# Eight row tiles of the first layer turned on VectorE and moved by DMA, half of the moves issued by SyncE and half by ScalarE

### What does this kernel compute?

```python
deg = jnp.maximum((adj != 0).astype(jnp.float32).sum(-1), 1.0)
# layer 0
dis = (adj.sum(axis=1) + 1e-8) ** (-0.5)
h = (dis[:, None] * adj * dis[None, :]) @ x
x = _layernorm(x + (h @ W.T + b))
# layer 1
scores = (x @ W_Q) @ (x @ W_K).T * adj / sqrt(512)
x = _layernorm(x + softmax(scores, axis=1) @ (x @ W_V))
# layer 2
a = (x @ Wq.T + bq) @ (x @ Wk.T + bk).T / sqrt(512) + adj + adj
x = _layernorm(x + softmax(a) @ (x @ Wv.T + bv))
# layer 3
dinv = rsqrt(deg)
pooled = (dinv * (adj + eye) * dinv) @ x + x
x = _layernorm(x + relu(pooled @ W + b))
```

### What does the change do?

The row tiles 5, 7, ..., 19 of layer 0 (eight of 22) are no longer turned by TensorE. VectorE flips them, SyncE issues the eight moves of half 0 and ScalarE the eight moves of half 1, and the parts are taken from `columns` in two halves. SyncE's list in layer 0 is put in another order: the load of tile t+3 now stands behind `store_turned(0, t - 1, ...)`. The places in `blocks` and `columns` that layer 0 used for returning x tiles and for split weights are now taken from `qT` (a ring of two in place of five) and `w16`.

```diff
+FLIPPED_FIRST = tuple(range(5, TILES - 1, 2))
...
-            return X_RING // 2 if l == 1 else X_RING
+            return 2 if l == 1 else X_RING
...
+            if l == 1:
+                return qT[:, r, :, :, :].rearrange("p h k n -> p (h k n)").bitcast(F32)
...
-        unit_halves = columns_flat[:, 0:KD * D].bitcast(F16).rearrange("p (h n) -> p h n", h=2)
-        first_halves = w16[:, :, :, :].rearrange("p h k n -> p h (k n)")
+        unit_halves = w16[:, :, :, :].rearrange("p h k n -> p h (k n)")
...
 def body(t, s, l=l):                                  # SyncE
-                    if l == 0 and t < 2:
+                    if l == 0 and not last:
                         if first:
                             for pair in range(2):
                                 load(0, pair + 2, pair)
...
                             fetch_turned(1, t - 2)
                         if not first:
                             store_turned(0, t - 1, 1 - s)
-                        if not is_tail(t) and not first:
+                        if t + 2 in FLIPPED_FIRST:
+                            load(0, t + 3, 1 - s)
+                            move(0, t + 2, s)
                             keep(t + 1, 1 - s)
+                        elif not is_tail(t) and not first:
+                            keep(t + 1, 1 - s)
+                            if t + 3 < TILES:
+                                load(0, t + 3, 1 - s)
...
 def aggregate(t, s, l=l):                             # TensorE
-                    if is_attention[l] and not is_end(t):
+                    if is_attention[l] and not is_end(t) or l == 0 and t in FLIPPED_FIRST:
                         for h in range(2):
                             pe.wait_ge(half_lo[h], inner(l, t) + 1)
...
-                            if not is_tail(t):
+                            if not is_tail(t) and t + 1 not in FLIPPED_FIRST:
                                 turn_group(t + 1, 1 - s, g)
...
+                def second_moves(t):                  # ScalarE
+
+                    act.wait_ge(flipped, inner(0, t) + 1)
+                    at_least(act, half_lo[1], inner(0, t))
+                    for i in (2, 3):
+                        for g in range(GROUPS):
+                            act.dma_start(columns[g * SQ:(g + 1) * SQ, i, :, :],
+                                          blocks[i * SQ:(i + 1) * SQ, g, :, :]).then_inc(moved[1], 16)
...
-                    if l == 0 and not is_tail(t):
+                    if l == 0 and t + 1 in FLIPPED_FIRST:
+                        split_hi_of(t + 1, 1 - s)
+                    elif l == 0 and not is_tail(t):
                         copy_tail(t + 1, 1 - s)
                         for g in range(CHUNKS):
                             hi_of_group(t + 1, 1 - s, g)
...
+                    if l == 0 and t + 2 in FLIPPED_FIRST:
+                        second_moves(t + 2)
...
 def rows(t, s, l=l):                                  # VectorE
                     for g in range(CHUNKS):
-                        if l == 0 and not is_tail(t):
+                        if l == 0 and t + 2 in FLIPPED_FIRST and g == 4:
+                            flip(0, t + 2, s)
+                        if l == 0 and t + 1 in FLIPPED_FIRST:
+                            if g in (0, 2):
+                                split_lo_of(t + 1, 1 - s, (g // 2,))
+                        elif l == 0 and not is_tail(t):
                             lo_of_group(t + 1, 1 - s, g)
                         if not first:
                             if g == 1:
                                 update(t - 1, 1 - s)
                             if g == 3:
                                 normalise(t - 1, 1 - s)
                             if g == 4 and l == 0:
                                 flip_x(t - 1, 1 - s)
```

More of the change, by code:

```diff
@@ L283, in group_bank @@
         def group_bank(l, t, s, g):
-            return turn_bank[(nth_group(l, t, g) if l == 0 and isinstance(t, int) and t < 2 else s * CHUNKS + g) % 4]
+            return turn_bank[(nth_group(0, t, g) if l == 0 else s * CHUNKS + g) % 4]
         w_in = {i: sem(f"w_in{i}") for i in (WK1, WQ2, WK2, WV2, W0, WQ1)}
@@ L392, in graph_layers, with inner_before, turned_before @@
         INNER = TILES - 2
+        FLIPS = len(FLIPPED_FIRST)
+        def inner_before(l):
+            return FLIPS + (l - 1) * INNER
         def inner(l, t):
-            return (l - 1) * INNER + t - 1
+            return FLIPPED_FIRST.index(t) if l == 0 else inner_before(l) + t - 1
+        def turned_before(t):
+            return len([i for i in range(t) if i not in FLIPPED_FIRST])
         def ends_before(l, t):
-            return TILES * min(l, 1) + 2 * max(l - 1, 0) + (t if l == 0 else t // (TILES - 1))
+            return turned_before(t) if l == 0 else turned_before(TILES) + 2 * (l - 1) + t // (TILES - 1)
         PAIR = [(0, 0), (0, 1), (0, 2), (1, 0), (0, 3), (1, 1), (0, 4), (1, 2), (0, 5), (1, 3), (1, 4), (1, 5)]
@@ L499, in load @@
                     else:
-                        sp.wait_ge(flipped, (l - 1) * INNER)
-                elif l == 0 or isinstance(t, int) and t == 2:
+                        sp.wait_ge(flipped, inner_before(l))
+                elif l == 0 and t - 2 not in FLIPPED_FIRST or isinstance(t, int) and t == 2:
                     sp.wait_ge(group_turned, groups_of(l, t - 2))
@@ L513, in move @@
                     sp.sem_inc(flip_due, 1)
-                for h in range(2):
+                for h in range(2 if l else 1):
                     at_least(sp, half_lo[h], n)
@@ L539, in fetch_turned @@
                     for h in range(2):
-                        sp.wait_ge((moved if t < X_RING // 2 else half_lo)[h], (l - 1) * INNER * (MOVED if t < X_RING // 2 else 1))
+                        sp.wait_ge((moved if t < X_RING // 2 else half_lo)[h], inner_before(l) * (MOVED if t < X_RING // 2 else 1))
                 sp.dma_start(x_arrival_slot(l, t), xt_dram[l - 1, t]).then_inc(x_back[t % x_ring(l)], 16)
             def keep(t, s):
-                sp.wait_ge(group_lo, groups_of(0, t))
+                if t in FLIPPED_FIRST:
+                    for h in range(2):
+                        sp.wait_ge(half_lo[h], inner(0, t) + 1)
+                else:
+                    sp.wait_ge(group_lo, groups_of(0, t))
                 if not isinstance(t, int):
@@ L777, in project @@
                             if l == 1:
-                                pe.wait_ge(group_lo, CHUNKS * TILES)
+                                pe.wait_ge(group_lo, CHUNKS * ends_before(1, 0))
                             else:
@@ L878, in aggregate @@
                         if l == 0:
-                            if not is_tail(t):
+                            if not is_tail(t) and t + 1 not in FLIPPED_FIRST:
                                 turn_group(t + 1, 1 - s, g)
-                            pe.wait_ge(group_lo, CHUNKS * t + g + 1)
+                            if t not in FLIPPED_FIRST:
+                                pe.wait_ge(group_lo, nth_group(0, t, g) + 1)
                         if is_attention[l]:
@@ L977, in _ @@
                     act.wait_ge(scales_set, 1)
-                    nc.scalar.activation(first_halves[:, 0, :], slot(W0T), ACT.Copy, scale=early_scale[:, 0:1]).then_inc(split_hi, 1)
+                    nc.scalar.activation(unit_halves[:, 0, :], slot(W0T), ACT.Copy, scale=early_scale[:, 0:1]).then_inc(split_hi, 1)
                 elif o < 3:
@@ L1018, in split_hi_of @@
                         act.wait_ge(kept[1], 16 * TILES // 2)
+                    if l == 0:
+                        act.wait_ge(kept[s], per_slot(0, t, s) - 16)
                     for h in range(2):
                         act.wait_ge(moved[h], (inner(l, t) + 1) * MOVED)
-                        nc.scalar.activation(half_of_pT(s, h), columns[:, 2 * h:2 * h + 2, :, :], ACT.Copy, scale=2.0 ** P_BITS)\
+                        nc.scalar.activation(half_of_pT(s, h), columns[:, 2 * h:2 * h + 2, :, :], ACT.Copy,
+                                             scale=2.0 ** P_BITS if l else ascale[:, 0:1])\
                             .then_inc(half_hi[h], 1)
+                def second_moves(t):
[5 more added lines that the diff above has]
+                                          blocks[i * SQ:(i + 1) * SQ, g, :, :]).then_inc(moved[1], 16)
                 def copy_tail(t, s, l=l):
@@ L1212, in _ @@
             dve.wait_ge(split_hi, 1)
-            nc.vector.scalar_tensor_tensor(first_halves[:, 1, :], slot(W0T), early_scale[:, 0:1], first_halves[:, 0, :],
+            nc.vector.scalar_tensor_tensor(unit_halves[:, 1, :], slot(W0T), early_scale[:, 0:1], unit_halves[:, 0, :],
                                            ALU.mult, ALU.subtract).then_inc(split_lo, 1)
@@ L1270, in flip @@
                 n = inner(l, t)
-                dve.wait_ge(exps_done, (l - 1) * TILES + t + 1)
+                if l:
+                    dve.wait_ge(exps_done, (l - 1) * TILES + t + 1)
```

(8 more changed lines are left out.)

### What does the profiler show before the change?

How to read it: one execution, slowest core, us unless ns; L and a number is a source line. 1 busy time by engine, 2 the same in 40 slices (tenths; PEclk the granted TensorE clock), 3 DMA queues, 4 the chain that set the end, 5 groups by cost and what they waited for, 6 DMA issues and landing times.

```text
span 2314.9 us, 33774 instructions
## 1 busy us (share of the span) xinstructions
PE 2263.3 (98%) x12815; PEld 1154.1 (50%) x12815; DVE 1419.9 (61%) x2670; ACT 560.8 (24%) x743; POOL 162.5 (7%) x292
## 2 busy tenths in 40 slices
PE   7989999999999999999999999999999999999997
PEld 4545555545555555554554555555555554444443
DVE  5885666554666766677675566666666667333333
ACT  3872333221222122221233222122221224100000
POOL 0001111110000000000000000000000000011111
PEclk9999999999999999999999999999999999999999
DMA  9747877860344444433453144444433446133342
GB/s 371 286 175 266 292 263 274 295 209 1 103 125 126 125 116 125 123 111 112 120 162 106 36 130 125 126 117 124 124 109 112 119 107 197 42 138 134 134 147 93
DMA packets 121453, 347.16 MB, mean 150 GB/s; under 512 B 22078, under 2 KB 55870, under 8 KB 103202
## 3 DMA queue, kind: packets, MB, share of 16 engines
q1 hardware_dynamic: 107026, 298.03, 40.1%
q0 software_dynamic: 14336, 47.89, 6.1%
HBM read 209.67 MB, written 78.49 MB: 124 GB/s over the span
## 4 chain that ended last, share of the span: by engine, by line
PE 86%; DVE 4%; SPq 3%; issue 3%; ACT 2%; DMA 2%; POOL 0%; DVEq 0%; ACTq 0%; POOLq 0%
PE bank L898 46%; PE bank L815 23%; PE bank L786 8%; PE bank L800 5%; PE bank L836 2%; SPq L520 2%; PE bank L852 1%; ACT junk L958 1%; DMA m<-in_L_gnn_Wv 1%; DVE cmax L1400 1%; PE bank L727 1%; ACT arow L1061 0%; DMA pT<-in_adj 0%; DVE pT L1340 0%; DVE deg L1191 0%
## 5 line engine op out<-in xcount | busy, mean ns | idle before, releaser
L898 PE MATMUL bank<-v,pT 128*128 128x512 f16 x5248 | 1163.3, 380 | 5.7 <-DMA pT<-turned_adjacency 2.7
L898 PEld LDWEIGHTS bank<-v,pT 128*128 128x128 f16 x5248 | 512.2, 98 | 592.8 <-issue 12.6
L815 PE MATMUL bank<-xT,qT 128*128 128x512 f16 (+1 forms) x3168 | 617.4, 354 | 0.5 <-DVE qT L1377 0.5
L815 PEld LDWEIGHTS bank<-xT,qT 128*128 128x128 f16 x3168 | 293.3, 98 | 312.2 <-DVE qT L1377 1.0
L1021 ACT ACTIVATE pT<-columns 128x1408 f16<-128x1408 f32 x80 | 110.2, 1377 | 561.2 <-DMA columns<-blocks 561.2
L786 PE MATMUL bank<-w,xT 128*128 128x512 f16 x1056 | 231.7, 379 | 2.5 <-ACT v L1004 1.7
L1061 ACT ACTIVATE arow<-arow,negmax,const 128x2708 f32<-128x2708 f32 x44 | 116.3, 2643 | 371.9 <-DVE negmax L1418 196.7
L1275 DVE STREAM_TRANSPOSE blocks<-arow 128x2688 f32<-128x2688 f32 x40 | 119.1, 2978 | 120.2 <-ACT arow L1061 120.2
L786 PEld LDWEIGHTS bank<-w,xT 128*128 128x128 f16 x1056 | 102.3, 98 | 128.3 <-issue 8.3
L1400 DVE TENSOR_REDUCE cmax<-arow 128x1 f32<-128x512 f32 (+1 forms) x264 | 158.9, 615 | 2.5
L1353 DVE SCALAR_TENSOR_TENSOR pT<-bank,ascale,pT 128x512 f16<-128x512 f32 x132 | 87.9, 679 | 96.2 <-ACT pT L1043 95.6
(11 more groups left out here) (188 smaller groups left out, 1325.0 us busy)
## 6 DMA issues: line engine op xcount, KB each, us to landing
arow<-in_adj SPq DMA_DIRECT2D x67, 1354.0 KB, 6.4
columns<-blocks SPq DMA_DIRECT2D x640, 88.0 KB, 2.1
turned_adjacency<-pT SPq DMA_DIRECT2D x22, 1376.0 KB, 6.2
pT<-turned_adjacency SPq DMA_DIRECT2D x22, 1376.0 KB, 5.8
x_rows<-xn POOLq DMA_DIRECT2D x66, 256.0 KB, 2.4
x_turned<-xt SPq DMA_DIRECT2D x264, 64.0 KB, 4.6
xr<-x_rows POOLq DMA_DIRECT2D x66, 256.0 KB, 3.1
blocks<-x_turned SPq DMA_DIRECT2D x46, 256.0 KB, 6.4
```

The source lines that it names most:

```text
L815: last = nc.tensor.matmul(b[:, 0:w], qT[:, s, qh, k, :], xT[:, xh, k, 512 * c:512 * c + w], start=(n == 0), stop=(n == 3 * KD - 1))
L898: last = nc.tensor.matmul(out_bank[s][:, :], pT[:, s, ph * TILES + k, :], v16[:, k, vh, :], start=(k == 0 and ph + vh == 0), stop=(k == TI ...
```

### How fast was the old version?

| what | value |
|---|---|
| time, median of 3 runs | 2317.12 us (2312.85 to 2317.84) |
| profiled execution: its time, its span | 2316.43 us, 2314.9 us |
| PE, DVE, ACT busy share of the span | 98%, 61%, 24% |
| stretch 300 to 340 us (layer 0): PE busy, DVE busy, ACT busy | 40.00, 27.84, 13.16 us of 40 |
| same stretch: granted TensorE clock, DMA share, rate | 1.00, 0.91, 322 GB/s |
| stretch 260 to 300 us: DMA share, rate | 0.79, 286 GB/s |
| `arow<-in_adj`, 260 to 400 us: size, issue to landing, median | 1354 KB, 9.7 us |
| `columns<-blocks`, whole span: size, issue to landing, median | 88 KB, 2.1 us |
| VectorE's five operations of an `update` (321.08 to 323.63 us) | 2.55 us |
| an issue of `arow<-in_adj` on SyncE's queue | 0.44 us |
| span of layer 0's `turn_group` transposes on PE | 138.4 to 493.4 us, 484 of them |

### What was expected?

TensorE, never idle, sets layer 0's pace, but each flipped tile's chain would outlast its work: eight pairs at 1.6 to 4 us, mostly near 2.8, cost 22 us, giving 2339 us, range 2306 to 2362.

### What happened to the run time?

The kernel now needs 3.7% more time.

| kernel | median | range | ratio to before (95% interval) |
|---|---|---|---|
| before | 2314.92 us | 2312.85 to 2317.84 | |
| after | 2401.55 us | 2399.5 to 2403.95 | 1.0373 (1.0359 to 1.0386) |

The change makes the kernel 86.6 us slower. The forecast had the direction, at 2339 us, but the time lies far above its range. The profiled execution has a span of 2400.0 us, against 2314.9 us before.

What follows compares the result with a forecast made beforehand.

Steps and rivals of the forecast that it cites:

- The saving of about 20 us in transposes: TensorE, layer 0: dropping a flipped tile's 22 transposes of 0.12 us saves about 2.5 us, eight times: 20 us.
- The mechanism: Layer 0: serial chain from flip to last low part ends at S+34.0, TensorE's two aggregations at S+29.9; it waits 4 us.
- the length of the pair of tiles: Layer 0: a pair takes 34 us in place of 32.4, 36 with load delays; eight pairs cost 22 us.
- SyncE released: SyncE, standing in store_turned, is freed near S+17.2, after flip, tail squares, two delayed group parts and x flip.
- the issues: SyncE's queue after release: eight moves issued at 0.59 us each, after four stores and a load of 0.44.
- The start of the flip: VectorE: normalise ends at 327.61, S+11.6, S being the aggregation's start near 316.0; then the flip of 2.98 us.
- The delay of its load: The next load, now behind keep and store_turned, may delay the flip; the pair then takes 36 us.
- The landing of the last move at 2.1 us: SyncE's last move lands 2.1 us after the issues, at S+26.3, more if the load's 1354 KB are in front.
- the stores: SyncE issues four stores in 1.78 us after its release from store_turned, before the load and the moves.
- The low parts with the update between, 7.75 us: After landing: high part 1.38 us, low half 1.9, update 2.55, other low half 1.9, ending at S+34.0.
- is earlier and does not matter: ScalarE's half of the moves comes earlier than SyncE's and adds nothing to the chain.
- The strongest way to the other side: Moves land earlier, low halves ready by S+30, nearly all 20 us kept: 2298 us; chance of faster by over 0.2% 0.15.

### Why the forecast had the direction and missed the size

The main cause: in layer 0 a flipped tile hangs on one serial chain: VectorE's normalise and flip, SyncE's stores, load and moves, their landing, high part, low part, update, low part. The end of that chain releases both the next row's load and TensorE's restart, on which the next flip waits, so it closes on itself, in 40.3 to 47.8 us, where TensorE needs some 30 us for the two tiles in it and took 32.4 before. TensorE waits 89.1 us in eight waits, restarts at half its clock (about 17 us) and saves 20.4 us of transposes, which makes 86 of the measured 86.6 us (2314.92 to 2401.55 us), within some 4 us. That it is mostly the order and less the bytes was shown by runs: with SyncE's eight moves put ahead of its stores and its load, and nothing else changed, the kernel took 2358.39 us, half of the loss; with the next row's load put early as well, 2345.4 us; with nine tenths of the moved bytes left out and the order kept, 2377.36 us, so 62 us of the loss stay and 24 go with the bytes. With no tile flipped and all side changes in place it took 2314.97 us, as before.

- **The saving of about 20 us in transposes**: right in size (20.4 us by the period), and swallowed, as forecast.
- **The mechanism** (flip, SyncE held in store_turned, stores, load, moves, landing, high part, low part, update, low part, longer than two aggregations): right. It is the second half of the chain in the profile.
- **The step that failed is the length of the pair of tiles, forecast as 34 us in place of 32.4, and 36 if the load delays.** It was 43.0 us on the mean of seven, and 40.3 in the shortest. In that one, with S the end of the low parts that TensorE waits for (332.63 us), the 6.3 us over 34.0 are: the flip 2.2 later, SyncE released 1.1 sooner behind it, the issues 1.7 longer, the landing 3.2 longer, the rest 0.4. The next points take the terms one by one.
- **The start of the flip.** It was taken as TensorE's pace before: normalise ends at S+11.6, then the flip. Measured, the flip started right behind normalise at S+13.8. TensorE's first group after the wait took 5.1 us in place of 3.03, and normalise stands behind TensorE's groups, so the slow clock, for which the forecast had no term, lengthens the chain itself. The row had landed by S+12.8. The delay of its load, which the forecast named as a possible extra, is small in the profile: VectorE stood idle for a row ahead of four of eight flips, 4.4 us in all.
- **The landing of the last move at 2.1 us** was the median of the kernel before, in which all of these moves stand in layers 1 and 2. Behind a load of 1354 KB and beside ScalarE's eight moves it was 5.3 us in that loop (from the end of the last issue, 359.51, to the high part, 364.77), and 7.1 us in the median of SyncE's moves. The high part began at S+32.1 and not S+26.3. The eight issues took 5.75 us in place of 4.72, and the stores 2.09 in place of 1.78. This is the term with the largest error, and the kernel with the moves put first shortened it: from SyncE's first move to the first high part it took 9.2 us on the mean, in place of 11.5.
- **The low parts with the update between, 7.75 us**: right, 8.2 us from the start of the high part to the end.
- **GpSimd was left out.** In two of the seven loops `rstd` came 8.64 and 9.11 us after the end of GpSimd's all-reduce, which held normalise and the flip: these took 47.8 and 47.6 us and the others 40.3 to 42.0, some 13 us together.
- **The half of the moves that ScalarE issues "is earlier and does not matter"** was right in its first part only. With all sixteen moves issued by SyncE the kernel took 2387.48 us, 14 us less. The early half buys nothing, as the update stands between the halves, and with its issues beside SyncE's the half that is waited for came 1.6 us later on the mean.
- **The strongest way to the other side**, moves landing early enough for nearly all of the 20 us: not reached in any run. With moves first and load early five loops came to 30.4 to 34.4 us, about the 32.4 of before, and two stayed at 47.

What stays open: the 30 us that remain in the two best orders tried. The profile puts the most of them in the two loops with the split weights (a load of 18.47 us, VectorE's reduction, GpSimd's all-reduce) and there also in ScalarE's moves, the last of which landed 8.33 us after its issue. A run that flipped ahead of normalise and let ScalarE issue earlier there shortened these two loops in its profile but took 2344.71 us, no less, so this is not shown. The best order with all sixteen moves by SyncE was not run.

### What carries over to other kernels?

Before work is moved from the bounding engine to a detour over other engines and DMA, follow the detour until it closes on itself: if what starts the next round (here the next row's load, and TensorE's own groups ahead of normalise) is released by the end of this one, the pace is the sum of all its steps, and neither idle shares nor engine totals show it. Place the DMAs that someone waits for ahead of stores and far loads in the issuing engine's list, and take their landing from a stretch with the same traffic. In this kernel a second issuer did not help, as issue time was not what ended the wait; look first at which half is waited for. A wait of TensorE also costs its restart, and where other engines pace themselves by its groups, that restart stands in their chain too.

### What did the runs show of the hardware?

- DMAs of 88 KB landed in 2.1 us in the median of the kernel before, but in 7.1 us behind a load of 1354 KB and beside a second issuing engine; with the same bytes moved ahead of the load, in 2.8 us (medians of SyncE's moves in layer 0).
- Splitting sixteen such DMAs over two issuing engines made the kernel slower by 14 us than issuing them all from one, in the order of the change.
- After waits of TensorE of 8 to 16 us the first group ran slow (the granted clock stood at 0.52, 1.2 GHz, in the first 4 us of work where it was read), and eight such restarts cost about 17 us. After waits of 0.2 to 1.7 us in the kernel with moves first and load early the first group took 3.05 us, as at full clock.
- GpSimd's next operation started 8.6 to 9.1 us after the recorded end of an all-reduce of 128x1 in three places of the kernel with the change, with its input ready. Each gap begins with MODIFY_POOL_CONFIG rows of 0.08 us in its queue (252.7 us, for one); what fills the rest no run here shows.
